# A fused picking one-hot, two message transfers of each group on ScalarE's queue, and another order of TensorE's products in a two-layer graph kernel

**Trace summary.** One profiled execution on the slowest core, in us unless ns is written; L12 is line 12 of the kernel. 1 busy time (PEld: TensorE's weight loads), 2 busy tenths in 40 slices (PEclk: granted clock), 3 DMA queues, 4 the chain that ended last, 5 costly groups with the idle time before them and its releaser, 6 DMA issues. The chain is left out here.

```text
span 1628.1 us, 39258 instructions
## 1 busy us (share of the span) xinstructions
PE 981.0 (60%) x13658; PEld 834.1 (51%) x13659; DVE 1325.6 (81%) x3122; ACT 728.5 (45%) x1864; POOL 1254.3 (77%) x1506
## 2 busy tenths in 40 slices
PE   3346656666665102333343333479999999999996
PEld 2235555555554101223332233468777777778875
DVE  6679999999998204966766675769999999999995
ACT  2258888888884101222222122224444444444443
POOL 7777777777777777777777777748888888888883
PEclk9767887878776555565555565569999999999998
DMA  9965555555554103444344432569999999999997
GB/s 304 155 124 122 125 122 117 117 124 123 122 125 108 45 13 88 115 109 113 95 112 98 110 81 75 138 128 206 201 206 202 202 203 202 201 203 208 210 201 86
DMA packets 507050, 229.55 MB, mean 141 GB/s; under 512 B 472141, under 2 KB 479565, under 8 KB 506173
## 3 DMA queue, kind: packets, MB, share of 16 engines
q0 software_dynamic: 148560, 98.39, 37.0%
q1 hardware_dynamic: 356558, 118.63, 34.2%
q10 hardware_dynamic: 1728, 9.94, 1.5%
HBM read 138.46 MB, written 88.33 MB: 139 GB/s over the span
## 5 line engine op out<-in xcount | busy, mean ns | idle before, releaser
L929 POOL DMA_INDIRECT by_win<-rows,idx_win x391 | 390.0, 997 | 127.7 <-issue 126.8
L922 POOL DMA_INDIRECT xg_all<-in_x_dram,src_i x390 | 396.0, 1015 | 119.6 <-issue 118.6
L1313 PE MATMUL ps<-ident,h 128*128 128x128 f32 x588 | 135.1, 373 | 289.2 <-DVE h L1076 218.5
L1401 ACT ACTIVATE sq<-xc 128x512 f32<-128x512 f32 x147 | 92.6, 630 | 468.9 <-DVE xc L1039 467.1
L1313 PEld LDWEIGHTS ps<-ident,h 128*128 128x128 f32 x588 | 91.3, 192 | 308.7 <-DVE h L1076 231.5
L1028 DVE TENSOR_REDUCE stat<-xg_all 128x8 f32<-128x512 f32 x49 | 33.4, 682 | 210.5 <-DMA xg_all<-in_x_dram,src_i 210.4
L757 POOL DMA_DIRECT2D rows<-flag_d x392 | 196.9, 536 | 3.3 <-issue 3.3
L1419 ACT ACTIVATE h<-xc,stat 128x64 f32<-128x64 f32 x784 | 196.2, 332 | 0.0
L1486 POOL DMA_DIRECT2D out_dram<-rows x97 | 162.7, 1677 | 27.3 <-ACT rows L1653 20.7
L1608 PE MATMUL ps<-w_sb,arena 128*96 128x64 f32 x1568 | 156.5, 254 | 0.0
L1608 PEld LDWEIGHTS ps<-w_sb,arena 128*96 128x96 f32 x1568 | 143.0, 167 | 22.7 <-issue 22.7
(11 more groups left out here) (213 smaller groups left out, 2630.7 us busy)
## 6 DMA issues: line engine op xcount, KB each, us to landing
rows<-message SPq DMA_DIRECT2D x784, 36.4 KB, 3.5
rows<-flag_d POOLq DMA_DIRECT2D x392, 72.0 KB, 4.1
out_dram<-rows POOLq DMA_DIRECT2D x97, 256.0 KB, 6.2
message<-m_row SPq DMA_DIRECT2D x48, 388.0 KB, 2.4
arena<-in_x_dram SPq DMA_DIRECT2D x70, 256.0 KB, 3.7
out_dram<-arena SPq DMA_DIRECT2D x70, 256.0 KB, 2.9
rows<-slot_d POOLq DMA_DIRECT2D x98, 144.0 KB, 4.0
by_win<-zeros ACTq DMA_DIRECT2D x12, 808.5 KB
```

Source lines behind the costliest of these rows:

```text
L922: nc.gpsimd.indirect_dma_start(out=xg[g % RX][:, t % GT, :], out_offset=None, in_=x, in_offset=bass.IndirectOffsetOnAxis(ap=(src_i[:, t:t ...
L929: nc.gpsimd.indirect_dma_start(out=by_win, out_offset=bass.IndirectOffsetOnAxis(ap=idx_win[0:parts, t:t + 1], axis=0), in_=rows[0:parts, t ...
L1313: last = nc.tensor.transpose(hT_of[n % 2][:, P * k:P * k + P], h[n % 2][:, 2 * k:2 * k + 2, :].rearrange("p a c -> p (a c)"), ident[:, :])
L1401: nc.scalar.activation(sq[:, :, :], xc[n % 2][:, :, :], ACT.Square).then_inc(ln["squared"], 1)
```

**Old kernel.**

| what | value |
|---|---|
| median time, 3 runs (lowest to highest) | 1625.49 us (1623.87 to 1632.58) |
| profiled execution, its time | 1629.84 us |
| its span | 1628.1 us |
| stretch 1200 to 1600 us: trips | 73 (count of each once-a-trip group of instructions) |
| the same stretch, busy share | VectorE 97.53, TensorE 94.36, ScalarE 47.35, GpSimd 83.79 % |
| the same stretch, granted TensorE clock | 1.00 |
| stretch 100 to 400 us, TensorE busy tenths and granted clock tenths in slices of 40.7 us | busy 5 to 6, clock 7 to 8 |
| SyncE's queue from 1399.88 us | 17 message transfers issued in 11.48 us |

**Task.**

```python
h = maximum(layernorm(x), 0)
msg = h[src] * edge_weight[:, None]                  # 50,000 x 64
agg = segment_sum(msg, dst, num_segments=N)
x = x + agg @ W_neigh + b_neigh + h @ W_self.T

# second layer: only edge_attr, the row index src and u[0] matter
seg_sum, seg_max, cnt = segments of edge_attr (50,000 x 32) over src
seg_mean = seg_sum / maximum(cnt, 1)
seg_max = where(cnt > 0, seg_max, 0)
x = x + relu(concat([seg_sum, seg_max, seg_mean, u[0]]) @ W1 + b1) @ W2 + b2
```

**Modification.** VectorE's subtraction of each window's first node (L1537) goes, and the picking one-hot (L1539) becomes one `scalar_tensor_tensor`, which subtracts the group's base from the key and compares with a new table `node_n` (made once by an iota on GpSimd, with 128 times the window's number in the group added). Transfers 6 and 7 of each group's eight messages are issued by ScalarE, in `fetch`, behind `value_high` of the trip before, three trips ahead of the data's use or so (for the first RING groups, ahead of the loop); SyncE issues the other six. In TensorE's trip `outer(g)` now comes ahead of `edges(g - 2)`. The waits in those functions stay as they are.

```diff
+        node_n = part_of(flat, P, GT, P)
...
-        near = [part_of(arena, SL, GT) for _ in range(2)]
...
+        BY_SYNC = GT - 2
...
+                own(nc.gpsimd.iota(node_n[:, :, :], [[P, GT], [1, P]], base=0, channel_multiplier=0,
+                                   allow_small_or_imprecise_dtypes=True))
...
-                at = [sp.alloc_register(f"at{k}") for k in range(GT)]
+                at = [sp.alloc_register(f"at{k}") for k in range(BY_SYNC)]
                 for g in range(WG):
                     b = g % RING
-                    sp.reg_load(at, starts[0:1, 0, g * GT:g * GT + GT])
+                    sp.reg_load(at, starts[0:1, 0, g * GT:g * GT + BY_SYNC])
                     if g >= RING:
                         sp.wait_ge(w["picked"], g - RING + 1)
-                    for k in range(GT):
+                    for k in range(BY_SYNC):
                         sp.dma_start(chunk[b][0:CH, k, :], message[bass.ds(sp.snap(at[k]), CH), :]).then_inc(ch_loaded[b], 16)
...
-                    own(nc.vector.tensor_tensor(near[c][:, :], chunk[b][0:CH, :, KEY], first_of[0:CH, g * GT:g * GT + GT],
-                                                ALU.subtract))
-                    nc.vector.tensor_tensor(pick[c][0:CH, :, :], iota_n[0:CH, :].unsqueeze(1).to_broadcast([CH, GT, P]),
-                                            near[c][:, :].unsqueeze(2).to_broadcast([CH, GT, P]),
-                                            ALU.is_equal).then_inc(w["pick"], 1)
+                    nc.vector.scalar_tensor_tensor(pick[c][0:CH, :, :], chunk[b][0:CH, :, KEY].unsqueeze(2).to_broadcast([CH, GT, P]),
+                                                   float(g * GT * P), node_n[0:CH, :, :],
+                                                   ALU.subtract, ALU.is_equal).then_inc(w["pick"], 1)
...
                     if g + 1 < WG:
                         permute(g + 1)
+                    outer(g)
                     if g >= 2:
                         edges(g - 2)
-                    outer(g)
                     neighbours(g)
...
+                at = [act.alloc_register(f"act_at{k}") for k in range(GT - BY_SYNC)]
+
+                def fetch(g):
+                    b = g % RING
+                    act.reg_load(at, starts[0:1, 0, g * GT + BY_SYNC:g * GT + GT])
+                    if g >= RING:
+                        act.wait_ge(w["picked"], g - RING + 1)
+                    for k in range(BY_SYNC, GT):
+                        act.dma_start(chunk[b][0:CH, k, :],
+                                      message[bass.ds(act.snap(at[k - BY_SYNC]), CH), :]).then_inc(ch_loaded[b], 16)
+
+                for g in range(RING):
+                    fetch(g)
                 for g in range(WG):
                     if g >= 1:
                         value_mid(g - 1)
...
                     if g >= 2:
                         finish(g - 2)
                     value_high(g)
+                    if g >= 1 and g + RING - 1 < WG:
+                        fetch(g + RING - 1)
```

**Effect.** New time over old: 1.2917, so slower.

| | before | after |
|---|---|---|
| median time | 1627.05 us (1617.19 to 1634.92) | 2101.19 us (2093.89 to 2109.3) |
| ratio | | 1.2917, 95% interval 1.288 to 1.2954 |
| span of the profiled execution | 1628.1 us | 2104.2 us |
| stretch 1200 to 1600 us: TensorE, VectorE busy | 94.36, 97.53 % | 87.79, 51.25 % |
| the same stretch, granted clock | 1.00 | 0.51 |

What follows compares the result with a forecast made beforehand. VectorE (97.5% busy) and TensorE (94.4%) shared the limit before; the new loop then takes 7.7 us a trip against 5.48. 98 x 2.2 = 215 us more gives 1840, moved up for the clock to 1850 us, range 1800 to 1950.

Steps and rivals of the forecast that it cites:

- the mechanism: In the last stage, TensorE's new order makes a longer loop through four engines: 7.7 us a trip against 5.48.
- The loop's length at full clock: Last stage, hidden products round to the scans: 2.58 + 1.75 + 0.87 + 0.1 + 2.38, 7.7 us a trip; 1840 us in all.
- The step that failed: the granted clock: TensorE's last stage: clock perhaps a little lower, loop products (about 3.8 us) longer, likeliest time up somewhat from 1840 to 1850 us.
- The other two parts: Last stage: fused one-hot and two transfers on ScalarE save some 0.2 us a VectorE trip, at most about 20 us by themselves.

**Why the prediction had the mechanism right and the size too small.**

**The main cause.** Moving the selecting products behind the output products is alone the cause of the loss: the kernel before with only that order took 2104.0 us (one run) against 1628.2, and the changed kernel without it took 1626.2. The order closes a loop through three engines (the forecast, which described it rightly, spoke of four). The selecting one-hot of group g may overwrite its buffer only when the selecting products of g - 2 are done; these now stand behind the output products, which wait for the ReLU of group g; and VectorE makes the scans of g + 1, which the next hidden products need, only behind that one-hot. With a third buffer for the one-hot its wait was gone, and the changed kernel took 1731.6 us (one run).

The traces show the order at work. Before, the selecting products ran from 1405.75 us, beside the ReLU of 1405.74. After, the output products started at 1608.64 us, right behind the ReLU, and the selecting ones only behind them, at 1611.84. The Trainium skill, page "TensorE: Matmul & The Clock Gate", section "Step-by-step: what each phase is for", says that matrix products stay in program order, and only weight loads are pulled ahead. The traces agree.

**The loop's length at full clock: right.** The forecast followed the loop once round, came to 7.7 us a trip, and from it to 1840 us. With 16 unread products a trip in TensorE's gaps the clock was 1.00 in the last stage, a trip took 7.66 us and the kernel 1848.8 us.

**The step that failed: the granted clock.** The forecast took the products in the loop, about 3.8 us, at nearly the full clock, as earlier stages with TensorE 5 to 6 tenths busy had a mean clock of 0.7 to 0.8, and added 10 us for it. In the changed kernel the clock was 0.50 in nearly all of the last stage: the hidden products took 2.30 us in place of 1.26, the fp32 output products 2.82 in place of 1.57, the selecting products 1.49 in place of 0.87. The trip became 10.49 us in place of 7.66. 0.50 is the lower level, 1.2 GHz; the earlier stages' mean of 0.8 was a mixture of the two levels (0.50 at 208 to 212 us, 1.00 at 216 to 220), and such a mean doesn't tell at which one another pattern of work settles. The price at the lower level could be read from the kernel before, whose last stage started at a clock of 0.50 (1070 to 1080 us):

```profile
1067.43 2.30 PE L1594 MATMUL ps<-arena,w1r 32*128 32x192 f32 x24 [1.37 <-DVE arena L1521]
...
1070.76 0.66 PE L1605 MATMUL ps<-rows 3*96 3x512 bf16 x1 [0.22 <-ACT arena L1660]
...
1073.96 1.49 PE L1619 MATMUL ps<-rows 97*128 97x64 bf16 x24
```

The output products start 3.33 us behind the hidden ones and take 3.20. Add 1.49 for the selecting products (taken from the picking ones, as the two take 0.91 and 0.87 at full clock), 0.1 for the semaphore and 2.38 for VectorE's one-hot and scans, as in the forecast: 10.5 us a trip. That is 98 x (10.5 - 5.5) = 490 us more, so about 2115 us, and this belonged at least within the range.

**The clock is worth 252 us.** 2101.2 us less the 1848.8 us with filled gaps (one run) is 252; the remaining 222 us over the 1627 of before are the loop itself. Two things tie the low clock to TensorE's idling. In the changed kernel the first trip of the loop ran at 1.00 and took 7.44 us, with idle stretches of 0.63, 0.78 and 0.79 us, and the clock fell at the end of it; the same happened once more at 1576 to 1588 us, where it had risen for a moment, with 0.55, 0.78 and 0.79 us. And the sixteen unread products a trip, put into those stretches, held it at 1.00 through the stage, although TensorE then had more to do. How long, how many or how close together such stretches must be was not tested: with the third buffer two a trip, of 0.56 and 0.78 us, left the clock at 1.00 nearly throughout.

The Trainium skill, page "TensorE: Matmul & The Clock Gate", section "A second HAM failure mode: psum-queue depth-cycling", tells of a kernel in which frequent short idles between groups of products let the clock swing between its two levels. The traces agree that short idles can be enough. Here the clock rested at 0.50 for most of the stage and rose only briefly, as to 0.78 at 1576 to 1588 us.

**Why the low clock stays: a reading, not tested by itself.** At the lower clock TensorE is 87.8% busy and still not granted more. The longer products lie in the loop, so the slower clock makes the trip longer, and TensorE still stands idle in it for the ReLU, ScalarE's copy and the scans. With the old order TensorE had work to go on with: there, with the fused one-hot and the transfers on ScalarE in, the clock fell at some 1428 us as well, TensorE was then busy for all of 1430 to 1440 us, and the clock was at 1.00 again from 1442.

**The other two parts.** The forecast said that the fused one-hot and the two transfers on ScalarE could bring 20 us at most by themselves. Without the new order the kernel took 1626.2 us, a ratio of 0.9971 (0.9936 to 1.0006): no gain that can be measured. The one-hot does take 1.21 us without the 0.16 us subtraction, and the waits for messages are gone; one trip was 5.15 us long. In another the two issues took 1.98 us on ScalarE's queue, delayed the ReLU, and TensorE stood still for 0.99 us. Behind longer such stretches, as of 1.40 us, the clock fell too, to a mean of 0.95 over 1200 to 1600 us where it had been 1.00. The forecast had no term for the two issues standing ahead of the ReLU. That they cancel the gain over the whole stage was read from one trace and not isolated.

**What to carry to other kernels.**

Before moving work behind a wait in an engine's program order, follow the buffer that this work sets free: if its next writer stands ahead of something that the same engine needs next, the two waits add up to a loop, however much slack each engine seems to have. Price such a loop twice, with TensorE's products at each of the two clock levels, since a loop that makes TensorE stand still may also bring its clock down and keep it there. A mean granted clock of another stage is a mixture and no price.

**What the runs showed of the hardware that was not expected.**

- Idle stretches of 0.6 to 0.8 us, three in a trip of 7.44 us, went before the fall of the clock from 1.00 to 0.50; 87.8% busy at 0.50 did not bring it back. With a third one-hot buffer idle stretches of 0.56 and 0.78 us in a trip of 6.50 us left it at 1.00 from 1200 to 1600 us, with TensorE 317.17 / 400 = 79% busy; it fell once, behind a stretch of 1.06 us.
- Useless products made the kernel faster: 16 more a trip, 252 us less.
- Two transfers issued from ScalarE's queue took 0.81 us, in some trips 1.98 to 2.12 us, and the engine's next instruction stood behind them.
